# A two-layer transformer kernel: another order of loads, statistics, decays and weight transposes in the opening

## What was changed

- SyncE loads sequence 0 of `x`, then W_qkvu (with a semaphore of its own), the other start weights, and sequences 1 to 3. ScalarE's queue issues the 17 loads of the slopes.
- VectorE waits for the slopes and negates them, takes statistics of and normalises the 4 tiles of sequence 0 alone, copies the turned W_qkvu, and spreads the other weights. The statistics and the normalisation of the other 12 tiles stand behind `decayed_k(0, t)` and ahead of `decay(1)`.
- ScalarE computes the decay tables ahead of the square root and of its weight copies. The square root of the other 12 tiles stands behind the first sequence's side work.
- TensorE turns W_qkvu alone at first (6 turns), then sequence 0, its q and k and the first scores; the other 10 turns follow, alternating over banks 4 and 7. The transposes of sequences 1 to 3 wait for all 16 tiles, as before.
- `wo0_nat` lies in the buffer of `ou` instead of that of `xnT`.

```diff
@@ -128,7 +128,7 @@
         out_done = sem("out_done")
-        ld_c, ld_w, ld_ug, ld_s, ld_l1 = (sem(n) for n in ("ld_c", "ld_w", "ld_ug", "ld_s", "ld_l1"))
+        ld_c, ld_qkvu, ld_w, ld_ug, ld_s, ld_l1 = (sem(n) for n in ("ld_c", "ld_qkvu", "ld_w", "ld_ug", "ld_s", "ld_l1"))
         v_chain = sem("v_chain")
@@ -527,7 +527,7 @@
         wo_nat = xn_st[:].rearrange("p t d -> p (t d)").rearrange("p (n q) -> p n q", q=P)
-        wo0_nat = xnT[:].rearrange("p c n -> p (c n)").rearrange("p (n q) -> p n q", q=P)
+        wo0_nat = ou.rearrange("p u r i -> p (u r) i")
         by_pair = lambda a: a.rearrange("p (g e d) -> p e g d", e=2, d=HD16)
@@ -537,6 +537,7 @@
                                          lambda ps, i=i: by_pair(ps[:, P * i:P * i + P])) for i in range(2)]
+            for c in range(DC):
                 yield wnat, c, [10, 11, 12], [(wqkv1T[:, c, :], lambda ps: ps[:, 0:QKV])]
@@ -544,6 +545,8 @@
         START = list(start_turns())
+        QKVU = 3 * DC
+        START_BANKS = [0, 1, 2, 3, 4, 7] + [(4, 7)[n % 2] for n in range(len(START) - QKVU)]
 
@@ -563,19 +566,16 @@
             sync.dma_start(con[:], consts).then_inc(ld_c, 16)
-            sync.dma_start(wnat[:, 0:8, :], W_qkvu.rearrange("(n p) d -> p n d", p=P)).then_inc(ld_w, 16)
             xv = x_in.rearrange("b (t p) d -> p (b t) d", p=P)
-            for b in range(B):
-                sync.dma_start(x[:, TB * b:TB * b + TB, :], xv[:, TB * b:TB * b + TB, :]).then_inc(ld_x[b], 16)
-            sync.dma_start(slope_b[:], slope.rearrange("h a b -> (a b h)").partition_broadcast(P)).then_inc(ld_s, 16)
-            for h in range(H16):
-                sync.dma_start(slope_p[HD16 * (h % 8):HD16 * (h % 8) + HD16, h // 8:h // 8 + 1],
-                               slope[h, :, 0].partition_broadcast(HD16)).then_inc(ld_s, 16)
+            sync.dma_start(x[:, 0:TB, :], xv[:, 0:TB, :]).then_inc(ld_x[0], 16)
+            sync.dma_start(wnat[:, 0:8, :], W_qkvu.rearrange("(n p) d -> p n d", p=P)).then_inc(ld_qkvu, 16)
             sync.dma_start(wnat[:, 8:10, :], W_out0.rearrange("(n p) d -> p n d", p=P)).then_inc(ld_w, 16)
...
             sync.dma_start(wnat[:, 13:15, :], Wo1.rearrange("(n p) d -> p n d", p=P)).then_inc(ld_w, 16)
+            for b in range(1, B):
+                sync.dma_start(x[:, TB * b:TB * b + TB, :], xv[:, TB * b:TB * b + TB, :]).then_inc(ld_x[b], 16)
             sync.dma_start(wugd[:, 0:8, :], W_up.rearrange("(n p) d -> p n d", p=P)).then_inc(ld_ug, 16)
@@ -744,13 +744,11 @@
 
-            return 1 if phase == 0 else phase + 2 * B - 1
+            return phase + 2 * B
 
...
             for t in range(NT):
-                if phase == 0 and t % TB == 0:
-                    v.wait_ge(ld_x[t // TB], 16)
                 vch.inc(nc.vector.bn_stats(st[:, t, :], src[:, t, :]))
@@ -781,14 +779,46 @@
             vch.wait(v)
-            dve_norm(v, 0, 1e-5)
             v.wait_ge(ld_s, 16 * 17)
-            v.wait_ge(ld_c, 16)
             nc.vector.tensor_scalar(nslope_b[:], slope_b[:], -1.0, None, ALU.mult).then_inc(slopes, 1)
...
 
-            v.wait_ge(ld_w, 16 * 6)
+            def first_statistics(tiles):
+                for t in tiles:
+                    v.wait_ge(ld_x[t // TB], 16)
+                    vch.inc(nc.vector.bn_stats(st[:, t, :], x[:, t, :]))
+                vch.wait(v)
+                for t in tiles:
+                    vch.inc(nc.vector.bn_aggr(mv[:, t, :], st[:, t, :]))
+                vch.wait(v)
+                rows = slice(tiles[0], tiles[-1] + 1)
+                nc.vector.tensor_scalar(var[:, rows], mv[:, rows, 1], 1e-5, None, ALU.add).then_inc(ln_var, 1)
+            def first_normalised(tiles, n):
+                v.wait_ge(ln_std, n)
+                rows = slice(tiles[0], tiles[-1] + 1)
+                vch.inc(nc.vector.reciprocal(rstd[:, rows], std[:, rows]))
+                vch.wait(v)
+                for t in tiles:
+                    nc.vector.tensor_scalar(xn[:, t, :], x[:, t, :], mv[:, t, 0:1], rstd[:, t:t + 1],
+                                            ALU.subtract, ALU.mult).then_inc(xn_all, 1)
+            def start_weights(turns):
+                for n in turns:
+                    _src, _c, _blocks, copies = START[n]
+                    v.wait_ge(wt_ps, n + 1)
+                    for dst, part in copies:
+                        ins = nc.vector.tensor_copy(dst, part(bank[START_BANKS[n]]))
+                    ins.then_inc(wt_sb[0], 1)
+            first_statistics(range(TB))
+            first_normalised(range(TB), 1)
+            start_weights(range(0, QKVU, 2))
+            v.wait_ge(ld_w, 16 * 5)
             for blk in range(DC):
@@ -798,16 +828,11 @@
             ins.then_inc(wo_spread, 1)
-            for n, (_src, _c, _blocks, copies) in enumerate(START):
-                if n % 2 == 0:
-                    v.wait_ge(wt_ps, n + 1)
-                    for dst, part in copies:
-                        ins = nc.vector.tensor_copy(dst, part(bank[n % 8]))
-                    ins.then_inc(wt_sb[0], 1)
             v.wait_ge(dec_exp, H16 + 2 * DC + 1)
...
             vch.inc(nc.vector.tensor_copy(same_head.rearrange("p (e g d) -> p e g d", e=2, d=HD16), by_pair(const("block"))))
+            start_weights(range(QKVU, len(START), 2))
             v.wait_ge(wt_ps, len(START))
@@ -900,7 +925,7 @@
                 rows = slice(TB * b, TB * b + TB)
-                v.wait_ge(ln_std, (phase - 1) * B + b + 2)
+                v.wait_ge(ln_std, (phase - 1) * B + b + 3)
                 vch.inc(nc.vector.reciprocal(rstd[:, rows], std[:, rows]))
@@ -929,6 +954,8 @@
                 decayed_k(0, t)
+            first_statistics(range(TB, NT))
+            first_normalised(range(TB, NT), 2)
             for s in range(LIN):
@@ -1263,9 +1290,11 @@
         def _(act):
+            nc.scalar.dma_start(slope_b[:], slope.rearrange("h a b -> (a b h)").partition_broadcast(P)).then_inc(ld_s, 16)
+            for h in range(H16):
+                nc.scalar.dma_start(slope_p[HD16 * (h % 8):HD16 * (h % 8) + HD16, h // 8:h // 8 + 1],
+                                    slope[h, :, 0].partition_broadcast(HD16)).then_inc(ld_s, 16)
             act.wait_ge(ld_c, 16)
-            act.wait_ge(ln_var, 1)
-            nc.scalar.activation(std[:], var[:], ACT.Sqrt).then_inc(ln_std, 1)
 
@@ -1273,10 +1302,9 @@
                     for dst, part in copies:
-                        ins = nc.scalar.activation(dst, part(bank[n % 8]), ACT.Copy)
+                        ins = nc.scalar.activation(dst, part(bank[START_BANKS[n]]), ACT.Copy)
                     ins.then_inc(wt_sb[1], 1)
 
-            start_weights(range(1, 9, 2))
             act.wait_ge(slopes, 2)
@@ -1286,7 +1314,9 @@
             nc.scalar.activation(KD, nslope_b[:], ACT.Exp, scale=const("left")).then_inc(dec_exp, 1)
-            start_weights(range(9, len(START), 2))
+            act.wait_ge(ln_var, 1)
+            nc.scalar.activation(std[:, 0:TB], var[:, 0:TB], ACT.Sqrt).then_inc(ln_std, 1)
+            start_weights(range(1, QKVU, 2))
 
@@ -1352,10 +1382,14 @@
                 rows = slice(TB * b, TB * b + TB)
-                act.wait_ge(ln_var, (phase - 1) * B + b + 2)
+                act.wait_ge(ln_var, (phase - 1) * B + b + 3)
                 nc.scalar.activation(std[:, rows], var[:, rows], ACT.Sqrt).then_inc(ln_std, 1)
 
-            lin_side([(kind, 0, i) for kind, i in LIN_FIRST])
+            lin_side([(kind, 0, i) for kind, i in LIN_FIRST[:6]])
+            start_weights(range(QKVU + 1, len(START), 2))
+            lin_side([(kind, 0, i) for kind, i in LIN_FIRST[6:]])
+            act.wait_ge(ln_var, 2)
+            nc.scalar.activation(std[:, TB:NT], var[:, TB:NT], ACT.Sqrt).then_inc(ln_std, 1)
             for s in range(LIN):
@@ -1565,20 +1599,22 @@
 
-            def turn_weights(turns, n0):
-                for n, (src, c, blocks, *_rest) in enumerate(turns):
-                    if n >= 8:
-                        pe.wait_ge(wt_sb[n % 2], (n0 + n - 8) // 2 + 1)
+            def turn_weights(turns):
+                for n in turns:
+                    src, c, blocks, *_rest = START[n]
+                    at = START_BANKS[n]
+                    if n >= QKVU:
+                        before = max(m for m in range(n) if START_BANKS[m] == at)
+                        pe.wait_ge(wt_sb[before % 2], before // 2 + 1)
                     if src is not wnat:
...
                     for i, blk in enumerate(blocks):
-                        ins = nc.tensor.transpose(bank[n % 8][:, P * i:P * i + P], src[:, blk, P * c:P * c + P], ident)
+                        ins = nc.tensor.transpose(bank[at][:, P * i:P * i + P], src[:, blk, P * c:P * c + P], ident)
                     ins.then_inc(wt_ps, 1)
 
-            pe.wait_ge(ld_w, 16 * 6)
-            turn_weights(START, 0)
-            for half in wt_sb:
-                pe.wait_ge(half, len(START) // 2)
+            pe.wait_ge(ld_qkvu, 16)
+            turn_weights(range(QKVU))
 
```

(11 more changed lines are left out.)

## What the kernel has to compute

```python
x = L0_attn_x                                     # (4, 512, 256)
x = x + _L0_attn_ref(_layernorm(x), L0_attn_slope_rate, L0_attn_W_qkvu, L0_attn_W_out)
x = x + _L0_ffn_ref(_layernorm(x), ..., W_up, W_gate, W_down)      # Walsh-Hadamard on both sides
x = x + _L1_attn_ref(_layernorm(x), L1_attn_Wq, L1_attn_Wk, L1_attn_Wv, L1_attn_Wo)
x = x + _L1_ffn_ref(_layernorm(x), ...)           # attention, then 4 of 16 experts per token

def _L0_attn_ref(x, slope_rate, W_qkvu, W_out):   # 16 heads of 16, blocks of 32
    q, k, v, u = split(x @ W_qkvu.T, 4)           # q, k through silu
    def step(kv, (qi, ki, vi)):
        none_diag = (qi * q_decay) @ kv
        diag = ((qi @ ki.T) * diag_decay) @ vi
        kv = block_decay * kv + (ki * k_decay).T @ vi
        return kv, none_diag + diag
    o = scan(step)                                # decays are exp(-slope * distance)
    return (u * o * rsqrt(mean(o * o) + eps)) @ W_out.T
```

## The kernel as it stood

| What | Value |
|---|---|
| time of the three executions | 2065.55 us median (2065.27 to 2067.07) |
| span of the profiled execution | 2059.1 us, granted TensorE clock 0.938 of full speed |
| TensorE busy over the span | 1800.5 us (87%) |
| VectorE, ScalarE, GpSimd busy | 1302.1 us (63%), 1062.9 us (52%), 902.9 us (44%) |
| TensorE busy from 0 to 35 us, 35 to 66 us | 6.91 us, 28.77 us |
| TensorE busy from 66 to 135 us | 69.00 us of 69 |
| TensorE busy from 135 to 170 us | 25.77 us of 35 |
| GpSimd busy from 66 to 135 us | 67.82 us of 69 |

### Its profile

The page is one execution under the profiler, slowest core; times in us unless marked ns, Lnnn a source line. Parts: engine busy times, 40 slices in busy tenths (PEclk is TensorE's granted clock), DMA queues, the critical chain, the costliest instruction groups (busy, mean ns, idle before and its releaser), DMA issues.

```text
span 2059.1 us, 32302 instructions
## 1 busy us (share of the span) xinstructions
PE 1800.5 (87%) x10666; PEld 1216.5 (59%) x10666; DVE 1302.1 (63%) x3898; ACT 1062.9 (52%) x2854; POOL 902.9 (44%) x1013
## 2 busy tenths in 40 slices
PE   4998899957888855999999999999999975799994
PEld 2666688833334323677777777777777755555552
DVE  5775544446776855778777777778777766422222
ACT  3333344325665542666666666666666652344441
POOL 3992000013212001555555555555555551588884
PEclk9999899958999986999999999999999995899997
DMA  5000020000001010000000000000000009155556
GB/s 155 1 1 1 2 62 1 1 0 1 1 1 42 1 44 0 1 1 1 1 1 1 1 1 1 1 1 1 1 1 1 1 1 327 39 84 83 83 83 166
DMA packets 61425, 61.69 MB, mean 30 GB/s; under 512 B 13136, under 2 KB 58320, under 8 KB 61264
## 3 DMA queue, kind: packets, MB, share of 16 engines
q0 software_dynamic: 15360, 20.98, 6.4%
q1 hardware_dynamic: 45904, 38.65, 5.8%
HBM read 40.48 MB, written 19.14 MB: 29 GB/s over the span
## 4 chain that ended last, share of the span: by engine, by line
PE 61%; DVE 17%; ACT 8%; issue 7%; POOL 4%; DMA 2%; SPq 0%; ACTq 0%; POOLq 0%; DVEq 0%
PE banks L1827 8%; PE banks L1787 7%; PE banks L1818 6%; PE banks L1809 5%; PE banks L1797 4%; DVE con L1093 3%; PE banks L2004 3%; PE banks L1631 3%; PE banks L1839 2%; POOL wdT L725 2%; PE banks L1881 2%; PE banks L1693 2%; PE banks L1901 2%; PE banks L1923 2%; PE banks L1856 2%
## 5 line engine op out<-in xcount | busy, mean ns | idle before, releaser
L1787 PE MATMUL banks<-wide_k,wide_q 128*128 128x512 f32 (+3 forms) x1024 | 309.5, 384 | 3.9 <-DVE con L1044 1.2
L1420 ACT ACTIVATE wugT<-wugT,con 128x512 f32<-128x512 f32 (+1 forms) x256 | 170.8, 668 | 127.3 <-DVE con L1044 127.2
L657 POOL TENSOR_TENSOR wugT<-wugT,con 128x512 f32<-128x512 f32 (+1 forms) x256 | 232.9, 935 | 2.3 <-DVE con L1016 2.2
L1044 DVE CUSTOM_DVE_ANT_0 wugT<-banks,wide_mask 128x512 f32<-128x512 f32 (+1 forms) x256 | 158.4, 619 | 94.4 <-PE banks L1787 88.0
L668 POOL TENSOR_TENSOR attn<-attn 128x320 f32<-128x320 f32 x128 | 111.3, 870 | 241.0 <-DVE attn L1004 241.0
L1787 PEld LDWEIGHTS banks<-wide_k,wide_q 128*128 128x128 f32 x1024 | 167.5, 191 | 71.3 <-issue 25.5
L1827 PE MATMUL banks<-late,attn 128*128 128x384 f32 x512 | 191.6, 498 | 2.0 <-DVE attn L1009 1.2
L1093 DVE TENSOR_REDUCE con<-banks 128x1 f32<-128x512 f32 x256 | 163.9, 682 | 43.6 <-PE banks L1869 43.3
L1809 PE MATMUL banks<-attn 128*64 128x256 f32 x1280 | 173.2, 392 | 0.0
L2004 PE MATMUL banks<-w,late 128*128 x320 | 158.2, 618 | 2.2 <-issue 1.3
L1251 DVE TENSOR_TENSOR late<-late,banks 128x256 f32<-128x256 f32 x80 | 33.7, 422 | 197.3 <-ACT late L1553 160.1
(11 more groups left out here) (310 smaller groups left out, 4228.9 us busy)
## 6 DMA issues: line engine op xcount, KB each, us to landing
w<-in_L_ffn_w_dram SPq DMA_DIRECT2D x32, 256.0 KB, 6.1
late<-in_L_ffn_w_dram SPq DMA_DIRECT2D x16, 256.0 KB, 6.2
y_rows<-wqkv1T SPq DMA_DIRECT2D x1, 2176.0 KB, 7.9
x<-in_L_attn_x_dram SPq DMA_DIRECT2D x4, 512.0 KB, 8.9
late<-in_L_ffn_wq_dram SPq DMA_DIRECT2D x2, 1024.0 KB, 7.3
late<-in_L_ffn_wo_dram SPq DMA_DIRECT2D x1, 2048.0 KB, 9.0
h_rows<-wugT SPq DMA_DIRECT2D x1, 2048.0 KB, 7.0
y_rows<-x SPq DMA_DIRECT2D x1, 2048.0 KB, 13.1
```

Of the source, the lines that this page charges most:

```text
L657: nc.gpsimd.tensor_tensor(p, p, rinv[:, m:m + 1].to_broadcast([P, n]), ALU.mult).then_inc(at.sem["norm"], 1)
L1044: nc.vector.tensor_tensor_reduce(at.prob(a)[:, 0:kk], sc, wide_mask[:, S - kk:S], -1.0, 3.0e38, ALU.add, ALU.min, negmax[:, a:a + 1]).then ...
L1420: nc.scalar.activation(at.prob(m)[:, 0:n], at.prob(m)[:, 0:n], ACT.Exp, bias=negmax[:, m:m + 1], scale=-1.0, accum_out=rowsum[:, m:m + 1]) ...
L1787: ins = nc.tensor.matmul(sbank[:, 0:keys], wide_q[:, side, i, qcols], wide_k[:, side, w, 0:keys], start=(w == 0), stop=(w == 1))
```

## A guess before measuring

TensorE's turn of sequence 1, waiting for all 16 normalised tiles, was taken to set the end. 2065.5 + 34 (turn late) + 3 (low clock) - 14 (coming back later) = 2088.5, so 2088 us, range 2074 to 2099.

## Timing with the edit

Slower: a run takes 0.92% more time than it did.

The changed kernel took 2084.03 us (median of 4; 2081.22 to 2090.75) against 2065.41 us before, a ratio of 1.0092 (95% interval 1.0075 to 1.011): 18.6 us slower. The profiled execution took 2085.3 us and spans 2083.4 us at a granted clock of 0.932.

A forecast was written before the change was run, and what follows sets the result against it.

The forecast's parts named there:

- The opening gets about 10 us shorter: TensorE's turn of sequence 0, at 34.91 us before, can start near 25 us: about 10 us gained.
- The ten moved weight turns cost TensorE about 5 us behind the first scores: TensorE behind the first scores: the moved weight turns cost about 5 us, since two banks alternate.
- Twelve normalisations take about 29 us: VectorE after the decayed keys: twelve tiles take turns with GpSimd's butterflies at 2.45 us each, about 29 us.
- Sequence 1 is turned at 99 us instead of 65: TensorE behind the second scores: the turn waits for all 16 tiles, with TensorE idle, 34 us lost.
- About 3 us are lost to the low clock after it: TensorE after the late turn of sequence 1: about 3 us lost at the low clock.
- About 14 us come back later: Later steps meet GpSimd less: idle 7.00 us behind the residual, a smaller one before, slow stretches after both; about 14 us.
- The strongest way to the other side: Norm not blocked, costs 4 us; turn only 9 us late; 16 us contention losses vanish: 2058 us. Faster by over 0.2%: 0.06.

## Looking back

### Why the prediction was right

The prediction was 2088 us, in a range of 2074 to 2099; the kernel took 2084.03 us. The main cause of the 18.6 us is this: the change leaves the normalisation of 12 of 16 tiles to a stretch in which GpSimd runs its Walsh-Hadamard butterflies, VectorE's normalisations then take turns with GpSimd's instructions (26.75 us for twelve instead of 3.96), and TensorE, which has to turn sequence 1 next, waits 36.49 us for them. With all 16 tiles normalised in the opening and the rest of the change kept, the kernel took 2063.58 us against 2063.49 for the one before on the same chip. With the butterflies left out the twelve took 3.96 us, and the change cost 8.8 us (2056.82 against 2047.99) instead of 18.6. So 8.8 us are the price of the new order by itself, and some 10 us more hang on the company of the butterflies.

Point by point:

- *The opening gets about 10 us shorter.* TensorE turned (transposed) the first sequence at 26.27 us instead of 34.91: 8.6 us. The slopes, estimated at 14 us, let VectorE go on at 15.70, 1.7 us later; the turn came 1.3 us later than the 25 us forecast.
- *The ten moved weight turns cost TensorE about 5 us behind the first scores.* They began at 40.90 us and the first work behind them at 45.46: 4.6 us, each turn waiting some 0.3 us for the copy that frees its bank.
- *Twelve normalisations take about 29 us, since each waits for one of GpSimd's butterflies.* They took 26.75: the first four took 7.73 us, beside butterflies that were shorter (1.89 to 1.94 us), and the other eight 2.4 each. The price was read from an update with two inputs in SBUF beside the butterflies (2.45 us each), and that the normalisation, with one such input, would be held too was read from four of them beside memsets (2.93 us for four). This reading carries the forecast: at 0.33 us each the twelve would have cost 4 us.
- *Sequence 1 is turned at 99 us instead of 65.* It was 97.51. VectorE came to the statistics at 63.48 us instead of the forecast 62, statistics and root took the forecast 7 us, and the twelve took 2 us less than forecast; the forecast's own parts add up to 98.
- *About 3 us are lost to the low clock after it.* The delay grew from 32.5 us at the turn of sequence 1 to 34.5 at that of sequence 2: 2 us. TensorE's first three groups behind the idle time took 1.94, 1.93 and 2.23 us, and 1.10, 1.08 and 1.98 in the kernel before, which makes up these 2 us. TensorE had been idle from 61 us; the granted clock was 0.50 of full speed (1.2 GHz, the lower of its two levels) from 66 to 101 us, and 1.00 (2.4 GHz) from 102 us.
- *About 14 us come back later.* This term was too small, and the least well founded: of its parts only the large idle time, 7.00 us, had a measured price, and the prediction put the same losses at 16 us in its case for the other side. Between the turns of sequences 2 and 3 the delay fell from 34.5 to 18.5 us: 16.0 came back. GpSimd ended 5.4 us earlier, and the stage ran later, so both idle times (2.23 and 7.00 us) went altogether. With the butterflies left out of the kernel before, its turn of sequence 3 came 16.9 us earlier, so almost all there was to win back was won.

The forecast added up to +23 us (34 + 3 - 14), and the same three terms measured are 32.5 + 2.0 - 16.0 = +18.5 us at the turn of sequence 3, about as much as the medians differ (18.6). That the sum agrees so closely with the medians is in part luck: in the profiled executions the delay goes on changing behind this stage. It is 20.6 us at the first GpSimd memset of the narrow-head attention, 28.0 at GpSimd's first sum of the wide-head one, and 24.3 at the end of the span. Between the first two of these, 100 us of the changed kernel had a mean granted clock of 0.91 where the same stretch of the kernel before had 0.98. The executions of the changed kernel lie 9.5 us apart, so this may be the execution and not the change, but no run tested it.

The strongest way to the other side had been that the normalisation is not held by GpSimd, sequence 1 is turned only 9 us late and all the old contention goes: that was to give 2058 us. With the butterflies left out, which makes this case true, sequence 1 was turned 6.6 us late and the changed kernel took 2056.82 us; the kernel before, without them too, took 2047.99.

The Trainium skill ("SBUF — State Buffer", section "Who interferes with whom") says that VectorE and GpSimd share a pair of SBUF ports as a lock held for a whole instruction; that a VectorE instruction in a two-port mode contends for it, and one with two SBUF inputs does against a GpSimd instruction that reads SBUF; and that copies and `tensor_scalar` can enter such a mode. The traces here agree with the taking of turns: the normalisation is a `tensor_scalar` and took 2.4 us each beside butterflies of 2.35, while statistics took 4.00 us for twelve beside the butterflies and 4.01 without them. That the normalisation ran in a two-port mode is an inference from this; no row shows the mode.

### What to carry to other kernels

Before a piece of one engine's work is moved out of an opening, look at what runs beside it at its new place, and price it there from a row of the same kind of instruction under the same company: here the same twelve instructions took 22.8 us longer. An engine that is off the critical path, GpSimd in this kernel, sets such prices, and pushing its work later can only move the bill: with the butterflies made to wait for the norm TensorE's first idle time fell from 36.49 to 9.50 us, and the kernel took 2085.22 us, no less than the changed one. And a gain at the front may not reach the next point where the engines wait for each other: with all 16 tiles normalised in the opening, 8.3 us won at sequence 0 were down to 0.45 at sequence 1.

### What the runs showed of the hardware

- A `tensor_scalar` of 128x256 in fp32 with two per-partition scalars took 0.33 us a tile alone (3.96 us for twelve) and 2.23 us beside the butterflies; one of 128x12 took 1.61 us instead of 0.17. So the small one was held as well.
- Not held beside the same butterflies: statistics (4.00 us for twelve against 4.01 alone), the reciprocal of 128x12 (0.23 us in both), and products with one input in PSUM (2.48 us for four, the same in both).
- A butterfly took 1.89 us in the first two stages of each transform (elements 1 and 2 apart) and 2.35 us from the third on, whether VectorE was idle or busy. In the changed kernel the third stage began at 38.38 us, while VectorE stood idle for 10.60 us, and the normalisations beside the first stages of the next transform did not make those longer:

```profile
36.41 1.90 POOL L634 TENSOR_TENSOR early<-early 128x1024 f32<-128x1024 f32 x1
38.38 2.35 POOL L633 TENSOR_TENSOR early<-early 128x1024 f32<-128x1024 f32 x1
41.48 0.56 DVE L814 COPY wqkv1T<-banks 128x384 f32<-128x384 f32 x1 [10.60 <-PE banks L1613]
...
71.97 1.90 POOL L633 TENSOR_TENSOR early<-early 128x1024 f32<-128x1024 f32 x1
```

- GpSimd is held too, by long products of VectorE with two SBUF inputs: the second butterfly of the first transform took 3.94 us in the kernel before, where it met VectorE's product of 128x2048, and 1.89 us in the changed kernel, where it did not.
- The new order of the loads and the slopes' queue let GpSimd start at 29.95 us instead of 32.58, and it was through 5.4 us earlier (163.1 against 168.5). The other 2.8 us are in the butterflies: the 52 of them took 123.4 us before and 120.6 in the changed kernel.
